# Gate bias on TensorE, gate denominator on ScalarE, and one joint layer-norm chain on GpSimd

**Profiler page.** How to read it: one execution, slowest core, us unless ns; L and a number is a source line. 1 busy time by engine, 2 the same in 40 slices (tenths; PEclk the granted TensorE clock), 3 DMA queues, 4 the chain that set the end, 5 groups by cost and what they waited for, 6 DMA issues and landing times.

```text
span 779.3 us, 29017 instructions
## 1 busy us (share of the span) xinstructions
PE 687.7 (88%) x7185; PEld 599.8 (77%) x7186; DVE 589.5 (76%) x1884; ACT 563.6 (72%) x1539; POOL 570.4 (73%) x707
## 2 busy tenths in 40 slices
PE   3589989898998989899898983799999999999984
PEld 1477777777777777777777762699999999999984
DVE  1479999999999999999999984366666556565553
ACT  3468888887888888888888861576777677677762
POOL 5645878788787877878788646376877878778685
PEclk9999999999999999999999995799999999999998
DMA  2867756464655646455464742254545545445453
GB/s 56 204 165 181 198 141 164 121 163 123 154 147 135 169 121 157 127 149 155 125 172 119 182 120 76 45 71 57 72 61 71 64 62 69 63 65 68 61 66 35
DMA packets 105668, 88.68 MB, mean 114 GB/s; under 512 B 12440, under 2 KB 90912, under 8 KB 105632
## 3 DMA queue, kind: packets, MB, share of 16 engines
q1 hardware_dynamic: 80960, 68.95, 33.9%
q0 software_dynamic: 24096, 19.03, 18.6%
q10 hardware_dynamic: 576, 0.27, 0.1%
HBM read 51.87 MB, written 36.32 MB: 113 GB/s over the span
## 4 chain that ended last, share of the span: by engine, by line
PE 49%; DMA 13%; DVE 13%; issue 11%; POOL 8%; SPq 3%; POOLq 1%; DVEq 1%; ACT 1%; ACTq 0%
PE psS L1076 6%; PE psT L938 6%; PE psO L953 6%; PE psT L1076 5%; PE psR L1088 5%; PE psQ L1088 5%; DMA out<-yw,xr 5%; PE psS L929 4%; DVE pT L780 4%; DMA kp<-qk_parts 3%; PE psQ L984 3%; DVE nmax L746 3%; DMA qk_parts<-parts 2%; DVE den L770 2%; SPq L440 2%
## 5 line engine op out<-in xcount | busy, mean ns | idle before, releaser
L592 POOL DMA_INDIRECT out<-yw,xr x136 | 211.6, 1556 | 76.8 <-DVE yw L903 37.0
L612 ACT ACTIVATE ex<-psS,nmax 128x256 f32<-128x256 f32 x512 | 216.2, 479 | 49.5 <-DVE nmax L746 45.1
L746 DVE TENSOR_REDUCE nmax<-psS 128x2 f32<-128x512 f32 x256 | 173.3, 677 | 39.0 <-PE psS L929 35.2
L543 POOL DMA_INDIRECT routed_rows<-rows,posi x128 | 127.2, 994 | 66.7 <-DVE posi L790 34.8
L780 DVE SCALAR_TENSOR_TENSOR pT<-adj_in,psT 128x512 f32<-128x512 f32 x256 | 170.8, 667 | 0.7 <-PE psT L938 0.6
L891 DVE TENSOR_SCALAR hT<-psT,b1T 128x128 f32<-128x128 f32 x272 | 82.9, 346 | 98.9 <-PE psT L1076 96.1
L938 PE MATMUL psT<-ident,ex 128*128 128x128 f32 x1024 | 155.8, 274 | 0.0
L938 PEld LDWEIGHTS psT<-ident,ex 128*128 128x128 f32 x1024 | 121.6, 142 | 3.7
L929 PE MATMUL psS<-kp,qp 96*128 96x256 bf16 x512 | 99.9, 277 | 15.7 <-DMA kp<-qk_parts 14.0
L953 PE MATMUL psO<-pT,vaug 128*32 128x128 f32 x2048 | 82.5, 279 | 30.1 <-DVE pT L780 29.7
L697 ACT ACTIVATE hT<-psS,b1T 128x128 f32<-128x128 f32 x272 | 84.0, 359 | 14.3 <-issue 12.3
(11 more groups left out here) (136 smaller groups left out, 1152.8 us busy)
## 6 DMA issues: line engine op xcount, KB each, us to landing
qk_parts<-parts SPq DMA_DIRECT2D x32, 384.0 KB, 2.7
xr<-routed_rows SPq DMA_DIRECT2D x136, 65.0 KB, 1.9
adj_in<-in_adj_t SPq DMA_DIRECT2D x32, 256.0 KB, 3.4
qp<-qk_parts SPq DMA_DIRECT2D x32, 192.0 KB
kp<-qk_parts SPq DMA_DIRECT2D x32, 192.0 KB
xin<-in_x SPq DMA_DIRECT2D x32, 128.0 KB, 3.3
qp<-qk_parts SPq DMA_DIRECT2D x32, 128.0 KB
kp<-qk_parts SPq DMA_DIRECT2D x32, 128.0 KB
```

The costliest lines, as they stand in the source:

```text
L543: g.indirect_dma_start(xs, bass.IndirectOffsetOnAxis(ap=posi[:, q, k:k + 1], axis=0), rows[:, q, c, s, :], None).then_inc(s_sc[q], DMA)
L592: g.indirect_dma_start(out, bass.IndirectOffsetOnAxis(ap=xr[:, v, D:D + 1].bitcast(U32), axis=0), yw[:, v, :], None, compute_op=ALU.add).t ...
L612: ins = s.activation(ex[:, m % 2, j * N:(j + 1) * N], psS[:, m % 2, j * N:(j + 1) * N], ACT.Exp, bias=nmax[:, m % 4, j:j + 1])
L746: v.tensor_reduce(nmax[:, (m + 2) % 4, :], psS[:, m % 2, :].rearrange("p (j k) -> p j k", j=2), AX.X, ALU.max, negate=True).then_inc(s_max, 1)
```

**Old kernel.**

| What | Value |
|---|---|
| Time, median of 3 runs | 783.64 us |
| The profiled execution | 781.01 us, span 779.3 us |
| Busy: PE / DVE / ACT / POOL | 687.7 / 589.5 / 563.6 / 570.4 us |
| Chain that ended last | PE 49%, DMA 13%, DVE 13%, issue 11%, POOL 8% |
| Its share by line `DVE den L770` | 2% |
| `xin<-in_x` load of 128 KB, issue to landing | 3.3 us |

**Task.**

```python
x = x + gnn(layernorm(x), adj)
x = x + ffn(layernorm(x))

# gnn: 8 heads of 16
scores = einsum('bhqd,bhkd->bhqk', q, k) / 4 + log(adj + 1e-6)
out = einsum('bhqk,bhkd->bhqd', softmax(scores), v) @ Wo.T + bo

# ffn: 8 experts, 128 -> 512 -> 128
gate_scores = x @ Wg.T + bg
topk_scores, topk_idx = top_k(gate_scores, 2)
topk_probs = softmax(topk_scores)
out = sum over the two: prob * (relu(x @ W1[e].T + b1[e]) @ W2[e].T + b2[e])
```

**Change tried.** Five things are done at once. TensorE adds the gate bias: `bg` is split into three bfloat16 parts in rows 0, 32 and 64 of an otherwise zero tile, and a product with a tile of ones accumulates it onto the scores, which VectorE then reads from PSUM. The exponential of the gate gap covers both slots (gap and 0) and ScalarE's accumulation gives the denominator. Two VectorE additions of the running position are one, and the running row lives in `posn`. The layer-norm chains of batch b+4 and batch b-1 on GpSimd become one chain over four columns, at the end of its body, behind the splitting and the residual. The first layer norm's statistics move one batch ahead and from groups 1 and 3 to groups 3 and 5, and the load of `xin` goes one batch further ahead, to behind the transfers of queries and keys.

```diff
@@ sync
-                if has(b, 4, NB):
-                    ge_apart(sp, s_xn, b + 3)
-                    ge(sp, s_xb, b + 3)
-                    sp.dma_start(chunks(xin[:, q, :]), batch_of(x_v, b + 4)).then_inc(s_xin[q], DMA)
...
                             sp.dma_start(dst[rows_n, q], src[at * HD:(at + n) * HD]).then_inc(s_pack[q], DMA)
+                if has(b, 5, NB):
+                    ge_apart(sp, s_xn, b + 4)
+                    ge(sp, s_xb, b + 4)
+                    sp.dma_start(chunks(xin[:, q, :]), batch_of(x_v, b + 5)).then_inc(s_xin[q], DMA)
@@ gpsimd: both old chains are removed; behind the splitting stand now the residual and
+                if has(b, 4, NB) or has(b, -1, NB):
+                    lo, hi = 0 if has(b, 4, NB) else NC, 2 * NC if has(b, -1, NB) else NC
...
+                    link(g.tensor_scalar(rstd[:, lo:hi], mv[:, lo:hi, 1], LN_EPS, None, ALU.add))
+                    link(g.tensor_tensor(rstd[:, lo:hi], rstd[:, lo:hi], neg_half[:, lo:hi], ALU.pow))
+                    link(g.tensor_tensor(shift[:, lo:hi], mv[:, lo:hi, 0], rstd[:, lo:hi], ALU.mult))
+                    g.tensor_tensor(shift[:, lo:hi], shift[:, lo:hi], minus1[:, lo:hi], ALU.mult).then_inc(s_rstd, 1)
@@ scalar, m == 6
-                            ins = s.activation(egap[:, c:c + 1], top[:, c, 0:1], ACT.Exp,
-                                               bias=top[:, c, 1:2], scale=-1.0)
+                            ins = s.activation(egap[:, c, :], top[:, c, 0:SLOTS], ACT.Exp, bias=top[:, c, 1:2],
+                                               scale=-1.0, accum_out=den2[:, c:c + 1])
@@ vector
                     if m == 7 and last:
-                        link.after()
-                        v.tensor_tensor(base[:, :], psR[:, NC * E:(NC + 1) * E], base[:, :], ALU.add).then_inc(s_rin, 1)
-                        dve.wait_ge(s_gexp, b - 1)
-                        link.count(v.tensor_scalar(den2[:, :], egap[:, :], 1.0, None, ALU.add))
+                        ge_apart(dve, s_rank, b - 1)
+                        ge(dve, s_rin, b - 2)
+                        v.tensor_tensor(posn[:, q2, :, :],
+                                        psR[:, 0:(NC + 1) * E].rearrange("p (c e) -> p c e", c=NC + 1),
+                                        posn[:, 1 - q2, NC, :].unsqueeze(1).broadcast_to([P, NC + 1, E]),
+                                        ALU.add).then_inc(s_rin, 1)
...
-                    if m == 1 and front:
+                    if m == 3 and front:        # bn_stats of xin, now of batch b + 4
...
-                    if m == 3 and last:
-                        dve.wait_ge(s_gate, b - 1)
-                        v.tensor_tensor(gate[:, :, :], psX[:, 0:NC * E].rearrange("p (c e) -> p c e", c=NC),
-                                        bg_bc[:, :].unsqueeze(1).broadcast_to([P, NC, E]), ALU.add).then_inc(s_gin, 1)
...
-                    if m == 3 and front:
+                    if m == 5 and front:        # bn_aggr of the same
...
-                    if m == 6 and last:
-                        dve.wait_ge(s_rank, b - 1)
-                        ge(dve, s_rin, b - 2)
-                        link.count(v.tensor_tensor(posn[:, :, :], psR[:, 0:NC * E].rearrange("p (c e) -> p c e", c=NC),
-                                                   base[:, :].unsqueeze(1).broadcast_to([P, NC, E]), ALU.add))
@@ tensor, m == 3
                         for c in range(NC):
-                            ins = t_.matmul(psX[:, c * E:(c + 1) * E], x2T[:, c * P:(c + 1) * P],
-                                            wgT[:, :], start=True, stop=True)
+                            t_.matmul(psX[:, c * E:(c + 1) * E], x2T[:, c * P:(c + 1) * P], wgT[:, :],
+                                      start=True, stop=False)
+                            ins = t_.matmul(psX[:, c * E:(c + 1) * E], ones_bf[:, :], bg_rows[:, :],
+                                            start=False, stop=True)
```

More of the change, by code:

```diff
@@ L161, in adj_moe_kernel @@
         ones_bf = sb("ones_bf", [P, P], BF16)
-        neg_half = sb("neg_half", [P, 2])
-        minus1 = sb("minus1", [P, 2])
+        neg_half = sb("neg_half", [P, 2 * NC])
+        minus1 = sb("minus1", [P, 2 * NC])
         adj_eps = sb("adj_eps", [P, 1])
@@ L183, in adj_moe_kernel @@
         stats = sb("stats", [P, NC, 6])
[L184 to L187, removed]
+        mv = sb("mv", [P, 2 * NC, 2])
+        rstd = sb("rstd", [P, 2 * NC])
+        shift = sb("shift", [P, 2 * NC])
         xn = sb("xn", [P, 2, NC * D])
@@ L203, in adj_moe_kernel @@
         stats2 = sb("stats2", [P, NC, 6])
[L204 to L207, removed]
         rows = sb("rows", [P, 2, NC, SLOTS, ROW])
         x2T = sb("x2T", [P, N])
-        gate = sb("gate", [P, NC, E])
+        bg_part = sb("bg_part", [P, 3, E], BF16)
+        bg_rest = sb("bg_rest", [P, 2, E])
+        bg_rows = sb("bg_rows", [P, E], BF16)
         top = sb("top", [P, NC, 8])
@@ L213, in adj_moe_kernel @@
         onehot = sb("onehot", [P, NC, SLOTS, E], BF16)
-        egap = sb("egap", [P, NC])
+        egap = sb("egap", [P, NC, SLOTS])
         den2 = sb("den2", [P, NC])
-        base = sb("base", [P, E])
-        posn = sb("posn", [P, NC, E])
+        posn = sb("posn", [P, 2, NC + 1, E])
         possel = sb("possel", [P, NC, SLOTS, E])
@@ L291, in adj_moe_kernel @@
         s_ln2 = sem("s_ln2")
-        s_rstd2 = sem("s_rstd2")
         s_x2 = sem("s_x2")
@@ L297, in adj_moe_kernel @@
         s_gate = sem("s_gate")
+        s_bg = sem("s_bg")
         s_top = sem("s_top")
@@ L364, in batches @@
         def batches(eng, body, chains=()):
-            pipeline(eng, body, -4, 4, (NB - 8) // 2, 2, NB + 3, chains)
+            pipeline(eng, body, -5, 4, (NB - 10) // 2, 2, NB + 3, chains)
         def tiles(eng, body, chains=()):
@@ L410, in body @@
             def body(b, i, par):
-                if has(b, 4, NB):
-                    _, q = use(i, par, 4)
-                    ge_apart(sp, s_xn, b + 3)
-                    ge(sp, s_xb, b + 3)
-                    sp.dma_start(chunks(xin[:, q, :]), batch_of(x_v, b + 4)).then_inc(s_xin[q], DMA)
-                if isinstance(b, int) and b == -4:
-                    small_weights()
                 if has(b, 1, NB):
@@ L440, in body @@
                             sp.dma_start(dst[rows_n, q], src[at * HD:(at + n) * HD]).then_inc(s_pack[q], DMA)
+                if has(b, 5, NB):
+                    _, q = use(i, par, 5)
+                    ge_apart(sp, s_xn, b + 4)
+                    ge(sp, s_xb, b + 4)
+                    sp.dma_start(chunks(xin[:, q, :]), batch_of(x_v, b + 5)).then_inc(s_xin[q], DMA)
+                if isinstance(b, int) and b == -5:
+                    small_weights()
                 if has(b, -2, NB):
@@ L511, in later_constants @@
                                   base=T, channel_multiplier=1))
-                for tile, step, n in ((base, CAP, E), (ebase, CAP, E), (iota_t, 1, NTILES)):
-                    link.count(g.iota(tile[:, :], pattern=[[step, n]], base=0, channel_multiplier=0,
+                for tile, step, n in ((posn[:, 1, NC, :], CAP, E), (ebase[:, :], CAP, E), (iota_t[:, :], 1, NTILES)):
+                    link.count(g.iota(tile, pattern=[[step, n]], base=0, channel_multiplier=0,
                                       allow_small_or_imprecise_dtypes=True))
@@ L544, in body @@
                                                  rows[:, q, c, s, :], None).then_inc(s_sc[q], DMA)
[L545 to L557, removed]
                 if isinstance(b, int) and b == -1:
@@ L567, in body @@
                                     ALU.subtract).then_inc(s_parts, 1)
[L568 to L577, removed]
+                if has(b, 3, NB):
+                    h, q = use(i, par, 3)
+                    if isinstance(b, int) and b == -3:
+                        pool.wait_ge(s_w, DMA * 7)
+                    pool.wait_ge(s_xin[q], DMA * (h + 1))
+                    g.tensor_tensor(chunks(x1[:, tile_span((b + 3) * NC, NC)]), chunks(xin[:, q, :]),
+                                    bo_bc[:, :].unsqueeze(1).broadcast_to([P, NC, D]), ALU.add).then_inc(s_xb, 1)
+                if has(b, 4, NB) or has(b, -1, NB):
+                    lo, hi = 0 if has(b, 4, NB) else NC, 2 * NC if has(b, -1, NB) else NC
+                    if has(b, 4, NB):
+                        ge_apart(pool, s_ln, b + 5)
+                        ge_apart(pool, s_xn, b + 4)
+                    if has(b, -1, NB):
+                        ge_apart(pool, s_ln2, b)
+                        ge_apart(pool, s_x2, b - 1)
+                    link(g.tensor_scalar(rstd[:, lo:hi], mv[:, lo:hi, 1], LN_EPS, None, ALU.add))
+                    link(g.tensor_tensor(rstd[:, lo:hi], rstd[:, lo:hi], neg_half[:, lo:hi], ALU.pow))
+                    link(g.tensor_tensor(shift[:, lo:hi], mv[:, lo:hi, 0], rstd[:, lo:hi], ALU.mult))
```

(76 more changed lines are left out.)

**Forecast.** TensorE was taken to bound most of each 13.70 us attention batch, with one wait for VectorE; 0.81 + 0.1 - 0.23 - 0.2 = 0.48 us, times 32 batches, saved about 15 us, giving 768 us, range 757 to 778.

**After the run.** The edit cost 0.87% of the run time.

The changed kernel took 789.64 us, the median of 7 runs (787.13 to 791.75), against 783.4 us for the kernel before (7 runs, 780.45 to 784.65): a ratio of 1.0087, with a 95% interval of 1.0063 to 1.011. It is slower by some 6 us. The profiled execution took 788.06 us.

The account below looks back on a forecast made before the run.

Parts of the forecast that it names:

- a gain of 0.48 us per batch: Attention stage: net saving per batch, 0.81 + 0.1 - 0.23 - 0.2 us, times 32 batches about 15 us.
- the way to the other side: Load of x landing 1 us too late, VectorE stalling every batch: 0.5 us per batch lost, about 800 us; slower 0.07.
- The sum: Attention stage, per batch: 0.81 + 0.1 saved on VectorE, less 0.23 for aggregation and 0.2 for TensorE's products: 0.48 us.
- the reason given against it: Load of x behind the attention operands' transfers: landing put at 3.3 us alone, statistics read by the next batch's fourth group.
- read as held: VectorE's gate denominator, ending at 234.77, taken as held until GpSimd's 1.15 us subtraction ended at 234.74.
- 0.81 us per batch from VectorE: Gate denominator, ahead of the product TensorE needs: moving it to ScalarE's exponential takes 0.81 us per batch off the chain.
- the four small operations that GpSimd loses: GpSimd, per batch: four small operations fewer, claimed to lie off the path, with no term in the 0.48 us.
- the cap of 0.93 us per batch: TensorE's waits for VectorE's product, 29.7 us in all, as the limit on what VectorE can give back.
- the added bias products: TensorE: two more bfloat16 products of eight columns per batch, like ones showing 166 ns each, overlapped; estimated cost 0.2 us.
- the moved aggregation: VectorE: layer norm's aggregation, two pieces, moves into the later stretch where TensorE waits for VectorE; cost 0.23 us per batch.

Follow-up runs that it names:

- two tiles added: The kernel before with only VectorE's denominator rewritten, as egap plus a tile of ones instead of plus a constant; 781.6 us, ratio 0.9996.

**Why the prediction was wrong.**

**The main cause: the load of x goes out too late for its reader.** The forecast was 768 us, faster, from a gain of 0.48 us per batch; a late load stood there only as the way to the other side, at about 800 us and with a chance of 0.07. It is what happened, though smaller than priced. In the changed kernel the load stands in program order behind a store of 2.73 us and six transfers whose issue took another 2.7 us; it was issued 6.0 us after the store and landed 3.76 us later, when VectorE had already stood idle for 0.94 us. The statistics waited 22.9 us in 20 of 26 batches between 66 and 440 us. With the load alone moved ahead of the wait for the store, the same kernel took 759.91 in place of 789.64 us, and no statistics of the loop waited. The 29.7 us are 5.8 us in the fill (72.13 against 77.91), 20.8 us in the loop (387.17 against 408.00) and 1.6 us in the expert stage, by the profiles, whose spans differ by 28.2 us.

**The step that failed: the wait for x was put at nothing.** The sum had no term for it, and the reason given against it counted the landing alone, 3.3 us, without what stands ahead of the load and without the moment at which its reader now comes. In the kernel before the load stood behind the same store and the same six transfers, issued 6.8 us after the store, and that did no harm: its statistics began 9.95 us after its issue. The change left the load at almost that place in the queue (6.0 us after the store) and moved the statistics to the batch ahead, so that they begin 3.9 us after the issue, which the landing fills. That "one batch further ahead" holds for the number of the batch loaded, but not for the time: the reader moved and the load did not. The trace of before had these times: store issued at 234.93 us, last of the six issues over at 240.58, load issued at 241.74, its statistics at 251.69.

**The wait is part of a closed loop.** Late statistics delay VectorE, so the positions, so GpSimd's scatter and splitting, so the store, so a later load. In the chain of waits one turn of this loop takes 27.8 us and spans two batches, so one long and one short batch add up to it: late in the loop the batches took turns at 14.8 and 13.0 us, and the mean, 13.80 us, is above the 13.70 us of before, though a batch that doesn't wait has 13.0 us. That a gain of 0.7 us per batch ended as a loss is the doing of the load's place against its reader, as the run with the load moved shows: 12.97 us in every batch.

**The denominator: rightly read as held, wrongly credited.** The forecast took 0.81 us per batch from VectorE, because the denominator leaves it. But the operation takes 0.16 us when GpSimd's splitting isn't running: with the layer-norm part of the change alone (the joint chain on GpSimd and the moved statistics) and the load moved as above, the denominator stayed on VectorE, averaged 160 ns (753 ns before), and the kernel took 765.32 us, 13.09 us per batch. With the gate part alone (bias on TensorE, denominator on ScalarE, one addition of positions), the denominator gone from VectorE, the kernel took 775.55 us: the next operation of the kind, the selection of positions, was now held, with 404 ns on average in place of 178. So the wait belonged to GpSimd's place in the batch, not to the denominator. Moving only the residual, GpSimd's addition of x and the output bias, behind its other work, so that the splitting no longer waits for it, cut the denominator to 434 ns and brought 773.94 us.

**GpSimd was not off the path.** The forecast had the four small operations that GpSimd loses as off the path. With the gate part alone, GpSimd's waits for positions fell from 30.0 to 4.9 us and TensorE's waits for keys rose from 1.5 to 10.0 us: GpSimd's operations and the transfers behind them held 28 of 100 us of the chain of waits, where in the kernel before they held nothing, and the batch stayed at 13.50 us. The layer-norm part, which shortens and reorders that sequence, goes to 13.09 us with the load moved. That the shorter sequence is the reason is argued from these rows; it wasn't run apart from the new order.

**What held.** TensorE's waits for the product, which the forecast named as the cap of 0.93 us per batch, went from 27.9 to 12.0 us between 66 and 440 us with the load moved, and the batch gained 13.70 - 12.97 = 0.73 us. Without the late load the change is worth 22 us, more than the 15 us of the sum. That time, 759.91 us, lies inside the forecast's range of 757 to 778 us, but by luck: most of the gain comes with the layer-norm part, and not from the gate as the sum had it. On top of the layer-norm part the gate part gave 4 to 5 us (765.32 to 759.91 us; 4 us by the ratios to the kernel before, 0.9775 and 0.9724). What the added bias products and the moved aggregation cost wasn't measured apart; the forecast's 0.2 and 0.23 us for them stay open, as does what ScalarE's two accumulator reads per batch cost (some 0.2 us each), for which the sum had no term. The cause of the 1.5 us that the expert stage took longer is open too: TensorE's granted clock there was 0.96 before, 0.95 after, and 0.96 again with the load moved.

**What to carry to other kernels.**

When a transfer moves within the program of the engine that issues it, add up all that this engine waits for and issues ahead of it, from the rows, and set the landing against the moment of the first reader. Do the same when only the reader moves: here the load kept its place and its statistics came some 6 us sooner after its issue. When a small operation is long, ask whose operation ends with it: here removing it handed part of the wait to the next operation of its kind, while reordering the other engine's work took the wait away. And look at whether waits vary from batch to batch; a short and a long batch in turn can point to a closed loop over two batches, which the chain of waits can confirm, and here the short one was what the kernel did once the loop was broken.

**What the runs showed of the hardware.**

An operation of VectorE on 128x2 or 128x32 elements that came while a GpSimd operation on 128x512 was running was held until that had ended: in four kernels the two ends lay within 0.05 us of each other (234.77 and 234.74 before, 235.29 and 235.27 with two tiles added, 231.12 and 231.10 with the residual moved, 233.07 and 233.02 with the gate part alone). It made no difference whether VectorE added a constant to one tile or added two tiles. The Trainium skill, page "SBUF — State Buffer", section "SBUF: two separate sides", says that VectorE and GpSimd share a pair of ports as an exclusive lock, held for a whole instruction, and names VectorE operations with two SBUF inputs among those concerned; the held addition of two tiles and the held selection agree, while the addition of a constant has only one SBUF input and was held all the same (the page also names operations in a two-port mode; no row shows whether this one ran in it). But not every GpSimd operation held one: with the layer-norm part alone and the load moved, the selection of positions, with two SBUF inputs, took its 0.18 us from 227.60 on, inside GpSimd's power on 128x4 elements, which by the profile ran from 226.95 to 228.00, and so in every batch of that loop from 100 to 400 us. There the measurement differs from the page and decides.

Issues of transfers by one engine have a price of their own: in the changed kernel six in a row took 0.33 to 0.42 us each and came 0.39 to 0.46 us apart.
